# Steps by halves of 32 in a pipelined recurrent block with an adapter

### What does this kernel compute?

```python
ctx = causal_ema(x, tau_ctx)
wg = sigmoid(concat([x, ctx]) @ Wg.T + bg)
gated = x * wg
h1 = gelu(x @ Wn1.T + bn1)
mod = 0.5 + sigmoid(h1 @ Wn2.T + bn2)                  # (B, T, D), D = 128 traces
traces = [causal_ema(gated * mod[..., d, None], tau_raws[d]) for d in range(128)]
temporal = einsum('dbtc,dc->btc', traces, softmax(blend, axis=0))
gate = sigmoid(temporal @ Wtemp.T + btemp)
soma = gelu(x @ Wsoma.T + bsoma)
x1 = x + layernorm((soma * gate) @ Wout.T) * gamma + beta
# adapter of each sequence, its weights picked by a language number
a = relu(x1 @ W1[lang] + b1[lang]) @ W2[lang] + b2[lang]      # 256 -> 64 -> 256
out = x1 + layernorm(x1 + a) * gamma2[lang] + beta2[lang]
```

### What does the change do?

A sequence is now two halves of 32 steps rather than four chunks of 16, with two steps interleaved; the second four sequences of a tile have their halves swapped (early and late). The lags stay 0 to 15 inside a chunk of 16; the tiles of `g`, `mod` and `temporal` are 16 half sequences of 32 columns. The state products run over 32 rows each, four of them on four row quarters, into four banks; their number stays 24 a pass. The carried sums have 32-column weights as before, with other powers and another split: 8 products in the first half, 16 in the second. The adapter's first product is one of 64 weight columns and 64 tokens per sequence, its second one in 64x64 blocks of the array, and one relu covers two sequences. VectorE handles the gated products and carried additions in two halves; decayed rows are two instructions and not three. The order of the stages on all engines is new.

```diff
...
+NI = 2
+HSEQ, HT = SEQ * NK // NI, NI * L
...
             def states(s, h, i):
...
-                for c in range(2):
-                    p, k = (2 * h + i, c) if i < 2 else (2 * h + c, NK - 2)
...
+                            for b in range(2):
+                                rows_b = early_rows(q, b)
+                                at = (h ^ k) * E
+                                m = pe.matmul(v_bank(s, f"state{h}", 2 * q + b)[:, at:at + E],
+                                              modrows[rows_b, k, h + 2 * q, :], grows[rows_b, h + 2 * q, :], start=True, stop=True)
...
+                for q in range(2):
                     for b in range(2):
...
+                        rows_b = late_rows(q, b)
+                        pe.matmul(v_bank(s, f"state{h}", 4 + 2 * q + b)[:, 0:E], modrows[rows_b, 0, h + 2 * q, :],
+                                  grows[rows_b, h + 2 * q, :], start=True, stop=True).then_inc(dve_filled, 1)
...
             def carried(s, h):
...
+                def from_states(at, group, start, stop):
+                    powers = carrypow[:, at * L:(at + 2) * L]
+                    for q in range(2):
+                        for b in range(2):
+                            tile = slice(2 * L * (2 * q + b), 2 * L * (2 * q + b + 1))
+                            last = pe.matmul(bank[tile, 0:E], powers, blended[:, group, q, b, :], start=start, stop=stop)
+                    return last
...
+            def down(bank, h, q, k):
+                at, p = slice(q * T, (q + 1) * T), 2 * h + q // 2
+                return pe.matmul(bank[h * H:(h + 1) * H, at], w1[:, p, k, (q % 2) * H:(q % 2 + 1) * H],
+                                 yT[:, k, h * HALF + q * T:h * HALF + (q + 1) * T], start=(k == 0), stop=(k == EH - 1))
+
+            def up(h, q):
+                b, i = q % 2, q // 2
+                half = slice(h * H, (h + 1) * H)
+                return pe.matmul(xbank[h][b * T:(b + 1) * T, i * E:(i + 1) * E], hid[half, q, :], w2[half, q, :],
+                                 start=True, stop=True)
...
             def gated_soma(s, e):
                 dve.wait_ge(gate_ready, EH * (s.n - 1) + e + 1)
-                dve.tensor_tensor(in_time(gs[:, e, :]), by_chunk_step(xbank[e][:]), in_time(soma[1 - s.par][:, e, :]), ALU.mult)\
-                    .then_inc(gs_ready, 1)
+                for h in range(2):
+                    last = dve.tensor_tensor(in_time(half_of(gs[:, e, :], h)), by_chunk_step(half_of(xbank[e], h), h),
+                                             in_time(half_of(soma[1 - s.par][:, e, :], h)), ALU.mult)
+                last.then_inc(gs_ready, 1)
...
             def blended_states(s, h, i):
...
+                    if i < 2:
+                        last = dve.tensor_tensor(blended[:, h:h + 2, q, b, :], bank[:].rearrange("d (j c) -> d j c", j=2),
+                                                 bw[:, None, :].to_broadcast([P, 2, E]), ALU.mult)
+                    else:
+                        last = dve.tensor_tensor(blended[:, 3, q, b, :], bank[:, 0:E], bw, ALU.mult)
...
```

More of the change, by code:

```diff
@@ L212, in build @@
         w1 = sb("w1", [P, PAIRS, EH, 2 * H])
-        w2 = sb("w2", [P, PAIRS, E])
+        w2 = sb("w2", [P, SEQ // 2, E])
         h1 = sb("h1", [P, TOK // 2])[:]
         soma = [sb(f"soma{i}", [P, EH, TOK]) for i in range(2)]
[L218 to L225, removed]
+        g = [sb(f"g{i}", [P, EH, HSEQ, HT]) for i in range(2)]
+        mod = [sb(f"mod{i}", [P, HSEQ, HT]) for i in range(2)]
+        mods = [sb(f"mods{i}", [P, 2, HSEQ, HT], F32R) for i in range(2)]
+        temporal = [sb(f"temporal{i}", [P, EH, HSEQ, HT]) for i in range(2)]
+        modrows = sb("modrows", [P, NI, PAIRS, D])
+        prod = sb("prod", [P, PRODS, TOK])
         grows = sb("grows", [P, PAIRS, E])
-        dec_raw = modrows[:, :, 0, :]
-        prod = sb("prod", [P, PRODS, TOK])
+        dec_raw = prod[:, 0, 0:NI * 5 * HT].rearrange("d (k t) -> d k t", t=5 * HT)
         lagw_raw = prod[:, PRODS // 2:, :].rearrange("d s t -> d (s t)").rearrange("d (j c) -> d j c", c=E)
-        blended = sb("blended", [P, 2, 2, NK - 1, E])
-        raw = blended[:].rearrange("c a b j e -> c (a b j e)")
+        blended = sb("blended", [P, 4, 2, 2, E])
+        raw = blended[:].rearrange("c g q b e -> c (g q b e)")
         wg_raw = raw[:, 0:2 * EH * E].rearrange("c (a k e) -> c a k e", a=2, e=E)
@@ L306, in build, with half_of, by_chunk_step, in_time @@
         LAG_ADDS = 2 * (2 * (LAGS - 2) + 1)
[L308 to L313, removed]
+        def half_of(ap, h):
+            return ap[:, h * HALF:(h + 1) * HALF]
+        def by_chunk_step(half_ap, h):
+            blocks = half_ap.rearrange("c (b p k) -> c b k p", k=NI, p=L)
+            return blocks if h == 0 else blocks[:, ::-1, :, :]
+        def in_time(half_ap):
+            return half_ap.rearrange("c (b k p) -> c b k p", k=NI, p=L)
+        def early_rows(q, b):
+            first = b * T + q * HT
+            return slice(first, first + HT)
+        def late_rows(q, b):
+            return early_rows(1 - q, b)
         def flat(ap):
@@ L353, in load_up @@
                         .then_inc(rows_loaded, 16)
-                    sp.dma_start(w2[half, q // 2, :], w2_d[bass.ds(lang_q, 1), :, :].rearrange("l a c -> (l a) c"))\
+                    sp.dma_start(w2[row_half, q % PAIRS, :], w2_d[bass.ds(lang_q, 1), :, :].rearrange("l a c -> (l a) c"))\
                         .then_inc(w2_loaded, 16)
@@ L532, in mod_turned @@
                 for p in range(PAIRS):
-                    last = pe.transpose(v_bank(s, "modT")[:, p * D:(p + 1) * D], mod[s.par][:, 2 * p:2 * p + 2, :], ident[:])
+                    last = pe.transpose(v_bank(s, "modT")[:, p * D:(p + 1) * D], mod[s.par][:, 4 * p:4 * p + 4, :], ident[:])
                 last.then_inc(dve_filled, 1)
@@ new lines, in up, with tail_w1 @@
+            def up(h, q):
[3 more added lines that the diff above has]
+                                 start=True, stop=True)
+            def tail_w1(s):
+                pe.wait_ge(act_taken, s.act("yT", 1) + 1)
+                pe.wait_ge(w1_loaded, 16 * SEQ * s.n)
+                fill_act(s.act("w1"))
+                for q in range(PAIRS):
+                    for k in range(EH):
+                        for h in range(2):
+                            last = down(a_bank(s, "w1"), h, q, k)
+                last.then_inc(act_filled, 1)
@@ new lines, in tail_w2 @@
+            def tail_w2(s):
+                pe.wait_ge(w2_loaded, 16 * SEQ * s.n)
+                pe.wait_ge(act_taken, s.act("w1") + 1)
+                if s.front:
+                    pe.wait_ge(g_ready, EH * (s.n + 2))
+                for i in range(2):
+                    for b in range(2):
+                        for h in range(2):
+                            last = up(h, 2 * i + b)
+                            if i == 1 and b == 1:
+                                last.then_inc(held_filled, 1)
@@ L607, in states @@
                     pe.wait_ge(act_taken, s.act("grows", h) + 1)
-                fill_dve(s.dve(f"state{h}", 2 * i + 1))
-                for c in range(2):
-                    p, k = (2 * h + i, c) if i < 2 else (2 * h + c, NK - 2)
-                    for b in range(2):
[L612 to L616, removed]
+                if i == 0:
+                    fill_dve(s.dve(f"state{h}", 3))
+                    for k in range(2):
+                        for q in range(2):
[4 more added lines that the diff above has]
+                                              modrows[rows_b, k, h + 2 * q, :], grows[rows_b, h + 2 * q, :], start=True, stop=True)
+                                if k == 1:
+                                    m.then_inc(dve_filled, 1)
+                    return
@@ L623, in carried @@
                 fill_act(s.act("carry", h))
-                pe.wait_ge(dve_taken, s.dve(f"state{h}", 5) + 1)
+                pe.wait_ge(dve_taken, s.dve(f"state{h}", 7) + 1)
                 bank = a_bank(s, "carry", h)
[L627 to L632, removed]
+                def from_states(at, group, start, stop):
+                    powers = carrypow[:, at * L:(at + 2) * L]
+                    for q in range(2):
+                        for b in range(2):
+                            tile = slice(2 * L * (2 * q + b), 2 * L * (2 * q + b + 1))
+                            last = pe.matmul(bank[tile, 0:E], powers, blended[:, group, q, b, :], start=start, stop=stop)
+                    return last
@@ L633, in carried @@
+                from_states(3, 1, True, False)
+                last = from_states(5, 3, False, True)
+                if h == 1:
+                    for b in range(2):
                         for q in range(2):
[L634 to L637, removed]
+                            for i in range(2):
+                                tile = slice(2 * L * (2 * q + i), 2 * L * (2 * q + i + 1))
```

(114 more changed lines are left out.)

224 lines of the change are left out of this document (99 added, 125 removed).

### What does the profiler show before the change?

How to read it: one execution, slowest core, us unless ns; L and a number is a source line. 1 busy time by engine, 2 the same in 40 slices (tenths; PEclk the granted TensorE clock), 3 DMA queues, 4 the chain that set the end, 5 groups by cost and what they waited for, 6 DMA issues and landing times.

```text
span 799.8 us, 15556 instructions
## 1 busy us (share of the span) xinstructions
PE 769.5 (96%) x4817; PEld 593.8 (74%) x4817; DVE 616.2 (77%) x1412; ACT 338.0 (42%) x669; POOL 568.9 (71%) x650
## 2 busy tenths in 40 slices
PE   6999999999999999999999999999999999999983
PEld 4777778687776877778677786877778687777752
DVE  6787786968778787777968778797777968778764
ACT  7534433444443443533444443444434444443321
POOL 4767868587776867868587776858768587776853
PEclk9999999999999999999999999999999999999997
DMA  3212142331413324142332413224141332313332
GB/s 119 80 56 77 44 128 67 91 121 43 131 47 113 93 54 132 47 126 67 94 118 53 130 40 122 81 64 125 48 136 54 105 106 55 132 42 99 83 106 69
DMA packets 79056, 69.98 MB, mean 87 GB/s; under 512 B 40307, under 2 KB 66686, under 8 KB 78974
## 3 DMA queue, kind: packets, MB, share of 16 engines
q1 hardware_dynamic: 78830, 68.86, 29.1%
q10 hardware_dynamic: 144, 0.13, 0.1%
HBM read 60.57 MB, written 8.39 MB: 86 GB/s over the span
## 4 chain that ended last, share of the span: by engine, by line
PE 63%; DVE 26%; issue 6%; SPq 2%; ACT 1%; DMA 1%; POOL 1%; DVEq 0%; ACTq 0%; POOLq 0%
PE vbank L428 14%; PE xbank L428 11%; PE xbank L555 7%; PE xbank L565 6%; PE vbank L613 6%; DVE blended L1310 6%; PE vbank L461 5%; PE abank L585 3%; DVE stats L1226 3%; DVE prod L1189 3%; DVE xbank L1271 3%; DVE y L1287 3%; DVE xbank L1276 2%; PE abank L513 2%; PE xbank L597 2%
## 5 line engine op out<-in xcount | busy, mean ns | idle before, releaser
L1062 POOL TENSOR_TENSOR temporal<-temporal,prod 128x480 f32<-128x480 f32 (+14 forms) x480 | 352.0, 733 | 144.9 <-DVE prod L1191 111.6
L428 PE MATMUL vbank<-mods,lagw 128*128 128x512 f32 (+8 forms) x864 | 225.3, 376 | 0.7 <-POOL mods L1030 0.7
L428 PEld LDWEIGHTS vbank<-mods,lagw 128*128 128x128 f32 x864 | 139.1, 189 | 33.0 <-issue 16.5
L1189 DVE TENSOR_TENSOR prod<-vbank,g 128x480 f32<-128x480 f32 (+7 forms) x256 | 136.7, 534 | 17.8 <-PE vbank L461 11.6
L1310 DVE TENSOR_TENSOR blended<-vbank,bw 128x512 f32<-128x512 f32 x192 | 121.8, 683 | 30.5 <-PE vbank L613 30.3
L613 PE MATMUL vbank<-grows,modrows 64*128 64x256 f32 x768 | 100.8, 394 | 1.5 <-DVE prod L1189 0.9
L428 PE MATMUL xbank<-xs,wg 128*128 128x512 f32 x360 | 95.1, 406 | 0.0
L1085 POOL TENSOR_TENSOR rows<-y,rows 128x1024 f32<-128x1024 f32 x30 | 71.5, 2384 | 27.7 <-DVE y L1256 26.5
L461 PE MATMUL vbank<-mod,lagw_far 128*128 128x32 f32 (+6 forms) x448 | 90.7, 284 | 0.0
L613 PEld LDWEIGHTS vbank<-grows,modrows 64*128 64x128 f32 x768 | 68.7, 186 | 22.5 <-issue 12.7
L461 PEld LDWEIGHTS vbank<-mod,lagw_far 128*128 128x128 f32 x448 | 80.3, 188 | 2.9
(11 more groups left out here) (137 smaller groups left out, 1143.0 us busy)
## 6 DMA issues: line engine op xcount, KB each, us to landing
rows<-in_rows SPq DMA_DIRECT2D x128, 192.0 KB, 3.3
w<-in_w SPq DMA_DIRECT2D x256, 64.0 KB, 2.7
xT<-in_xT SPq DMA_DIRECT2D x16, 512.0 KB, 3.9
xn<-in_x SPq DMA_DIRECT2D x16, 512.0 KB, 3.8
out_dram<-y SPq DMA_DIRECT2D x15, 512.0 KB, 3.0
blended<-in_wgT SPq DMA_DIRECT2D x1, 512.0 KB, 5.1
out_dram<-y SPq DMA_DIRECT2D x2, 256.0 KB, 2.2
blended<-in_wsT SPq DMA_DIRECT2D x1, 256.0 KB, 4.2
```

Source lines behind the costliest of these rows:

```text
L428: last = pe.matmul(out, w(a), x(b), start=start and i == 0, stop=stop and i == 2)
L1062: pool.tensor_tensor(to, to, frm, ALU.add).then_inc(lags_added, 1)
L1189: last = dve.tensor_tensor(to[:, :, NK * j:T], bank[:, :, NK * j:T], g[s.par][:, e, :, 0:T - NK * j], ALU.mult)
```

### What were the times without the change?

| | before |
|---|---|
| median of 3 runs | 801.05 us (800.97 to 804.22) |
| profiled execution, its own time | 801.59 us |
| its span | 799.8 us |
| TensorE (PE) busy | 769.5 us, 96% |
| weight loads (PEld) busy | 593.8 us, 74% |
| VectorE (DVE) busy | 616.2 us, 77% |
| ScalarE (ACT) busy | 338.0 us, 42% |
| GpSimd (POOL) busy | 568.9 us, 71% |
| chain that ended last | PE 63%, DVE 26%, issue 6%, SPq 2% |

### What did the forecast say?

TensorE was taken to bound a pass's first two thirds, VectorE the last; of 4 us saved on TensorE, 3 would come through, 45 us a pass, 47 us less over sixteen passes: 754 us, range 734 to 782.

### Faster or slower?

The kernel now needs 1.2% more time.

| | before | after |
|---|---|---|
| median | 801.38 us | 811.25 us |
| ratio | | 1.0117, 95% interval 1.0082 to 1.0152 |
| span of the profiled execution | 799.8 us | 808.0 us |
| TensorE busy | 769.5 us | 715.3 us |
| VectorE busy | 616.2 us | 603.6 us |

The kernel is 1.2% slower although TensorE and VectorE both have less to do. A pass is measured between the first transposes of the carried sums of two neighbouring passes; the figures are medians of the full passes. From the first to the fifteenth of these marks 668.0 us went by before and 668.7 after. So the passes neither gained nor lost to speak of (0.7 us over fourteen), and most of the 8.2 us between the two spans came at the ends: 4.2 up to the first mark (57.7 against 61.9), 3.3 behind the fifteenth.

A forecast was written before the change was run, and what follows sets the result against it.

The forecast's parts named there:

- TensorE loses 3.2 to 4.3 us a pass: TensorE's products in each pass: state products 2.4 to 3.2 us less, the adapter's second product 0.8 to 1.1 us less.
- both terms: On TensorE: state products from 131 to 65 to 81 ns a record; adapter's second product 0.8 to 1.1 us less.
- two terms put at nothing: On TensorE: no saving counted for the first adapter product or for the carried sums, which keep 48 records.
- Three of those four microseconds come through: Whole pass: of about 4 us saved on TensorE, 3 shorten the pass, to 45 us.
- so VectorE should get its work earlier: VectorE in each pass: the new order spreads states and adapter, so its work arrives earlier; no separate size given.
- VectorE gains 0.8 us of work: VectorE in each pass: cuts of products add about 1.5 us, one decayed product fewer returns 0.7; net 0.8 us.
- The sum: Whole kernel: 3 us less a pass over sixteen passes, 47 us less, giving 754 us.
- The way to the other side: Last third of each pass stays bound by VectorE, cuts add 0.8 us on sixteen passes: 814 us; slower 0.08.

### Why was the prediction wrong?

**The main cause.** The passes did not get shorter because the time that TensorE saved became waits, and the kernel ended slower because nothing then paid for 7.5 us more at its two ends (4.2 and 3.3). TensorE is busy 43.9 us in a pass and not 47.5, and the pass stays at 47.75 us (47.73 before): TensorE's waits grew from 0.25 to 3.88 us a pass. The largest, 1.44 us, is the filling of all four banks with one set of state products: TensorE starts it only when VectorE has read the last lag product out, and VectorE then stands idle 1.35 us until a bank is full. With one gated product moved into that wait the pass took 47.10 us and the kernel 798.61 us; with the products filling two banks at a time, so that fewer ran side by side and the large sets took TensorE 1.2 us longer a pass, it took 47.28 and 799.85 us. Either edit alone turns the ratio of 1.0117 into 0.995 or 0.996. This wait decides the sign, directly in the passes (9.1 of the 11.2 us by which the first edit shortened the span) and for the rest mostly in the first pass, where TensorE's clock then did not fall; it does not account for all of the missing gain. The old order of stages with the new layout was not run, so what the layout and the order cost is not told apart.

The Trainium skill, "TensorEngine Tiling (Array Packing)", section "Restrictions and Gotchas", says that different row tiles write to different PSUM banks. The kernel's four row quarters do write to four banks, which is its whole ring; no run here put two of them in one bank.

**TensorE loses 3.2 to 4.3 us a pass: right in the sum, in part by luck.** It lost 3.6 by medians, 3.76 between the two passes shown. State products fell from 131 ns a record to 72 in the sets of sixteen and 91 in those of eight (23.4 us for 256), and the adapter's 64x64 blocks run at 68 ns (1.09 us for 16); both terms came out, 2.6 and 1.0 us. But two terms put at nothing saved as well, the first adapter product 0.9 us (2.1 to 1.2) and the carried sums 0.7 (3.9 to 3.2), and TensorE's other products together took over a microsecond more, for which no run gives the reason.

**Three of those four microseconds come through: wrong, the step that failed.** The ground given was that the new order spreads the states, "so VectorE should get its work earlier". It gets it later: from the first transpose of the carried sums, the first blend began after 23.2 us before and after 26.9 us after the change. None of the 3 us came through. With the state products put back to 64 rows, which returned 2.7 us a pass to TensorE, the pass grew by 1.13 us; with the adapter's products issued twice, which returned 1.9, by 0.5. So some four tenths of the one and a quarter of the other had counted, about 1.6 us together if they add, which was not tried. The rest of the change takes as much again.

Shortening the four-bank wait gave back 0.5 to 0.65 us of that. The remaining 1 us was not isolated. TensorE waits 0.99 us a pass for VectorE's blends of the second half, and with three quarters of those left out the pass was 1.08 us shorter; this fits the 1.2 us of VectorE work that moved from the stretch led by TensorE into the one led by VectorE, but no run put that work back where it was. TensorE's other waits, 1.12 us for copies by ScalarE and 0.33 for VectorE's y, were not tried at all.

Issuing the states earlier gave 0.2 us a pass only (47.54, the kernel at 816.37); VectorE then waited 2.05 us for ScalarE. A changed ScalarE order on top of that and of the moved gated product gave nothing (47.85, the kernel at 820.47); GpSimd then waited 5.70 us for ScalarE, where it was 4.70.

**VectorE gains 0.8 us of work: wrong in sign.** Its busy time in a pass fell from 37.61 to 36.63 us. The forecast went by the lengths of single instructions, and by these the blends do cost 0.6 us more (eight of 684 and eight of 417 ns, for twelve of 683); but neighbours overlap a little, and their busy time rose by 0.2 only (7.6 to 7.8 us). The gated product into `g` was costed at the price of a plain one: it took 1098 ns for 512 elements before and 415 for each half of 256 after, so its cut saved time (2.2 to 1.5 us a pass).

**What was left out.** The sum multiplied a pass by sixteen and took start and end as fixed. The first carried sums came 4.2 us later, and the end took 3.3 us longer, which was not traced to a cause. With the first goes TensorE's clock: for 7 us of the first pass it was granted 0.51, the lower of its two levels, in this row of busy times after the change:

```profile
51.40:58.40 7.00, 6.20 (x24) 4.22 (x21) 3.65 (x8) 0.69 (x1) 4.76 (x7) 0.51 0.52 170
```

In the 13.4 us before that, TensorE had been busy 9.76 us; in the kernel before it was busy all 13.40, and the clock stayed at 1.00. From 38 to 65 us the mean granted clock was 1.00 in the kernel before, with the gated product moved and with two banks at a time, and their first carried sums came at 57.7, 59.3 and 58.9 us; it was 0.87 in the kernel after (61.9 us) and 0.81 in the two that issue the states earlier (66.8 and 67.2 us). How much of the delay is the clock's and how much the waits' was not separated.

**The way to the other side** gave 814 us, near the 811.25 measured, for another reason: it had VectorE's work grow. The work shrank; its idle time in the stretch that it leads grew from 0.23 to 1.57 us.

### What carries over to other kernels?

When two engines lead a pass in turn, time taken from one shortens only its own stretch, and only until the next engine is met: here that was about 1.1 us in either stretch. Before counting a saving, find in the new order when the other engine receives its first work and what it waits for; a faster producer that needs the whole ring of buffers at once takes away the overlap that the ring was for. A set that fills half the ring can be the better choice although its products follow each other more slowly: here 109 ns a record against 72, and the kernel was faster.

### What did the runs show of the hardware?

A strided write on VectorE can cost more than the elements do. The gated product into `g` before, with neighbouring elements written 16 bytes apart, took 1098 ns for 512; the product that only reads such a stride from PSUM took 692. With 8 bytes between them it takes 415 ns for 256, as much as a plain product of 256 (418). The stride alone was not varied. Before and after:

```profile
L1213 DVE TENSOR_TENSOR g<-xbank,xT 128x512 f32<-128x512 f32 x2 | 2.2, 1098 | 0.0
...
L1242 DVE TENSOR_TENSOR g<-xbank,xT 128x256 f32<-128x256 f32 x64 | 23.8, 415 | 0.0
```

The Trainium skill, "SBUF — State Buffer", section "Door 1: The DMA port swizzle", speaks of 16-byte lines in which at least two accesses must fall for full bandwidth. The two times agree with that: at 16 bytes every element meets a new line, at 8 bytes two share one.

TensorE's granted clock fell to 0.51, the lower of its two levels, in the first pass of one kernel and not in that of another whose TensorE was nearly as busy. In the kernel after it had been busy 9.76 us of the 13.4 us before the fall. With the gated product moved it was busy 10.11 us of the same 13.4 us, and the clock stayed at 1.00:

```profile
38.00:51.40 13.40, 10.11 (x91) 7.21 (x87) 10.97 (x25) 5.89 (x11) 7.58 (x11) 1.00 0.01 2
51.40:58.40 7.00, 6.19 (x52) 4.30 (x52) 4.99 (x11) 1.37 (x2) 5.64 (x9) 1.00 0.61 173
```

What decided between the two was not settled.
